# Routing steps at fixed items of the maxima, and GpSimd's work of a turn in another order

**Profiler page.** One profiled execution on the slowest core, in us unless ns is written; L12 is line 12 of the kernel. 1 busy time (PEld: TensorE's weight loads), 2 busy tenths in 40 slices (PEclk: granted clock), 3 DMA queues, 4 the chain that ended last, 5 costly groups with the idle time before them and its releaser, 6 DMA issues. The chain is left out here.

```text
span 4520.5 us, 62875 instructions
## 1 busy us (share of the span) xinstructions
PE 3080.6 (68%) x18225; PEld 1645.4 (36%) x18225; DVE 2331.7 (52%) x4204; ACT 1317.5 (29%) x2210; POOL 1684.6 (37%) x1993
## 2 busy tenths in 40 slices
PE   1466665555776768777776777686876728988880
PEld 1233233332333333333333333333333316656650
DVE  3355654332765556566665655565655634333333
ACT  0132233341233223233332322232332214333330
POOL 0000000002235353444444443535344447777770
PEclk9787786665887777787788877777777759898885
DMA  3454442544423233232323232322323223333337
GB/s 63 100 105 108 101 102 95 143 120 93 72 49 71 50 65 59 60 65 60 65 59 64 58 65 44 69 51 65 59 59 65 46 66 93 92 92 93 91 85 297
DMA packets 321968, 368.34 MB, mean 81 GB/s; under 512 B 85279, under 2 KB 253908, under 8 KB 318533
## 3 DMA queue, kind: packets, MB, share of 16 engines
q1 hardware_dynamic: 277185, 322.81, 32.0%
q0 software_dynamic: 33856, 34.20, 2.6%
q10 hardware_dynamic: 10788, 9.82, 0.7%
HBM read 207.23 MB, written 121.45 MB: 73 GB/s over the span
## 5 line engine op out<-in xcount | busy, mean ns | idle before, releaser
L1480 DVE TENSOR_REDUCE a_maxima<-psum 128x1 f32<-128x512 f32 (+4 forms) x1353 | 856.0, 645 | 441.9 <-PE psum L1755 221.3
L1426 ACT ACTIVATE a_probs<-psum 128x516 f32<-128x516 f32 (+5 forms) x1152 | 632.7, 596 | 1124.4 <-PE psum L1778 660.2
L1751 PE MATMUL psum<-a_split 96*128 96x512 bf16 (+3 forms) x1584 | 557.9, 396 | 466.4 <-DVE a_maxima L1480 459.9
L2058 POOL DMA_INDIRECT scratch_slots<-e_outs,e_x x544 | 533.7, 981 | 147.0 <-issue 125.3
L1348 POOL DMA_INDIRECT scratch_sorted<-a_copies,a_to_row x514 | 498.6, 970 | 163.8 <-issue 163.8
L1778 PE MATMUL psum<-a_biased 99*128 99x258 bf16 (+5 forms) x2304 | 513.5, 332 | 14.0 <-issue 14.0
L1751 PEld LDWEIGHTS psum<-a_split 96*128 96x128 bf16 x1584 | 160.8, 107 | 960.6 <-DVE a_maxima L1480 721.6
L1796 PE MATMUL psum<-a_probs,a_values 128*32 128x258 f32 (+4 forms) x4608 | 449.2, 465 | 0.1
L1345 POOL TENSOR_TENSOR a_passed<-a_passed 128x1 f32<-128x1 f32 x33 | 6.4, 194 | 1051.3 <-DVE a_to_row L1644 1051.3
L1275 POOL MEMSET a_values<- 128x512 f32 x2 | 1.1, 526 | 976.8 <-POOLq L129 976.8
L1778 PEld LDWEIGHTS psum<-a_biased 99*128 99x128 bf16 (+1 forms) x2304 | 258.4, 117 | 196.9 <-issue 134.4
(11 more groups left out here) (285 smaller groups left out, 4620.1 us busy)
## 6 DMA issues: line engine op xcount, KB each, us to landing
pixels<-x SPq DMA_DIRECT2D x224, 190.8 KB
a_biased<-a_split SPq DMA_DIRECT2D x33, 1154.2 KB, 8.2
a_split<-scratch_parts SPq DMA_DIRECT2D x204, 128.2 KB, 4.9
e_up<-scratch_up SPq DMA_DIRECT2D x138, 170.0 KB
scratch_parts<-a_parts SPq DMA_DIRECT2D x34, 577.1 KB, 4.2
e_x<-scratch_sorted SPq DMA_DIRECT2D x138, 132.0 KB
scratch_zh<-n_rows SPq DMA_DIRECT2D x33, 544.0 KB, 6.1
a_zh<-scratch_zh SPq DMA_DIRECT2D x33, 544.0 KB, 3.9
```

Of the source, the lines that this page charges most:

```text
L1426: act.activation(pr[(2 * x + half) % RING][0:keys, :, 0:n], psum[0:keys, b:b + 2, 0:n], ACT.Exp, scale=HD ** -0.5)\
L1480: dve.tensor_reduce(to, got, AX_X, ALU.max).then_inc(max_taken, 1)
L1751: ins = pe.matmul(bank[b][:, a * n:(a + 1) * n], x[0:SPLIT, h + a, P * tile:P * (tile + 1)], x[0:SPLIT, NH + (h + a) // 2, first:first + n ...
L2058: pool.indirect_dma_start(dram["slots"], bass.IndirectOffsetOnAxis(slots[r][:, a, :], 0), outs[r][:, a * D:(a + 1) * D], None, bounds_chec ...
```

**Starting point.**

| what | before |
|---|---|
| time, median of 3 runs | 4510.43 us (4486.71 to 4532.7) |
| profiled execution: its own time, its span | 4522.35 us, 4520.5 us |
| busy share of PE, DVE, ACT, POOL | 68%, 52%, 29%, 37% |
| idle time of VectorE at the logits, ended by GpSimd's roots | 322.2 us in 33 waits, the longest 23.0 us |
| first and last logits of the 33 | 1229.0 and 3656.9 us, 75.9 us from one to the next in the mean |
| granted TensorE clock, 2000 to 2073 us, and 2387 to 2460 us | 0.74, 0.85 of full speed |
| VectorE busy in the same stretches of 73 us | 42.93 us, 42.29 us |

**Task.**

```python
scores = jnp.einsum('bhtd,bhsd->bhts', q, k) / jnp.sqrt(jnp.float32(HD))
scores = jnp.where(causal[None, None], scores, jnp.float32(-1e+30))
att = jax.nn.softmax(scores, axis=-1)
y = jnp.einsum('bhts,bhsd->bhtd', att, v).transpose(0, 2, 1, 3).reshape(Bx, Tx, Cx)
x = x + y @ wo.T
flat = _rmsnorm(x, ln2_w).reshape(-1, Cx)
probs = jax.nn.softmax(flat @ router_w.T, axis=-1)
tp, ti = jax.lax.top_k(probs, TOPK)
tp = tp / (jnp.sum(tp, axis=-1, keepdims=True) + 1e-09)
...
for e in range(NE):
    hh = jax.nn.silu(flat @ w1[e].T) * (flat @ w3[e].T)
    out = out + weights[:, e:e + 1] * (hh @ w2[e].T)
```

**Change tried.** Routing steps get fixed items: the guess item 4, the logits item 8, the rows item 34. The logits wait for the scaled roots instead of the roots. GpSimd's turn becomes: roots and scaling of image k-1, the 16 DMAs of image k-2, the split of image k+2, the low halves of image k-1. Behind the last turn both remaining images and the last tokens follow. Here is the diff:

```diff
--- before.py
+++ after.py
@@ -946,40 +946,41 @@
 
 
 ROUTED = """power mean halved guess logit best gap mark mark_max first rest best2 mark2 mark2_weigh mark2_max second both
-    counts offsets base sum share plus weight1 weight2 slots slot_step pick place rows""".split()
-ROUTE_ACTS = "square exp high0 high1 exp2".split()
+    counts offsets base sum share plus pick place weight1 weight2 slots slot_step rows""".split()
+ROUTE_ACTS = "square exp exp2 high0 high1".split()
 ROUTE_POOLS = ("half " + " ".join(f"square_{a} product_{a} factor_{a} root_{a + 1}" for a in range(3)) + " scaled flat based low").split()
-ROUTE = """square power mean halved guess logit best gap exp high mark mark_max first rest best2 exp2 mark2 mark2_weigh mark2_max
-    second both rank counts offsets places base sum share plus weight1 weight2 slots slot_step pick place rows""".split()
+ROUTE = """square power mean halved guess logit best gap exp mark mark_max first rest best2 exp2 mark2 mark2_weigh
+    mark2_max second both rank counts offsets places base sum share plus pick place high weight1 weight2 slots
+    slot_step rows""".split()
 
 
 
 ROOT_BITS = 0x5F3759DF
 
 
+
+
+ROUTE_AT = dict(zip(ROUTE, [0, 1, 2, 3, 4, 8, 9, 10, 10] + list(range(11, 16)) + [15] + list(range(16, 22)) +
+                    [22, 22, 22] + list(range(23, 29)) + list(range(29, 35))))
+
+
 def routing_order(order):
 
 
-
-    steps, ranked, mixed, pause = list(ROUTE), [], [], 0
+    of_ranks = [("route", x) for x in ("counts", "offsets", "places")]
+    ranked, mixed, item = [], [], -1
     for x in order:
-        if ranked and x[0] in SHARED_KINDS:
+        if x[0] in SHARED_KINDS or x[0] == "max":
             mixed += ranked
             ranked = []
         mixed.append(x)
         if x[0] != "max":
             continue
-        mixed += ranked
-        ranked = []
-        if pause:
-            pause -= 1
-        elif steps:
-            step = steps.pop(0)
-            mixed.append((step, 0) if step == "rank" else ("route", step))
-            pause = step in ("square", "guess", "exp2")
-            if step == "rank":
-                ranked = [("route", steps.pop(0)) for _ in range(3)]
-    assert not steps and not ranked
+        item += 1
+        for y in ROUTE:
+            if ROUTE_AT[y] == item and ("route", y) not in of_ranks:
+                mixed.append((y, 0) if y == "rank" else ("route", y))
+                ranked = of_ranks if y == "rank" else ranked
     return mixed
 
 
@@ -1304,7 +1305,7 @@
             split_up(Image(0, 0), 6)
             split_up(Image(0, 1), 12)
 
-            def route(m, rows, tiles):
+            def scale(m, rows, tiles):
 
                 def of(ap):
                     return ap[0:rows, 0:tiles]
@@ -1334,12 +1335,17 @@
                 pool.tensor_tensor(f, x, to_all(rstd_scaled, rows, tiles, D), ALU.mult).then_inc(route_pools, 1)
                 first = zh[m.slot][0:rows, 0:tiles, XL:ZH]
                 pool.tensor_tensor(first, first, x, ALU.add).then_inc(route_pools, 1)
+
+            def split_copies(m, rows, tiles):
+
                 pool.wait_ge(route_acts, act_done(m, "high1"))
                 c = copies[0:rows, :, 0:tiles, :]
                 f = bass.AP(x_flat, 0, [[TILES * D, rows], [0, 2], [D, tiles], [1, D]])
                 pool.tensor_tensor(c[:, :, :, D:2 * D], f, c[:, :, :, 0:D], ALU.subtract).then_inc(route_pools, 1)
 
-                after("low")
+            def send(m, rows, tiles):
+
+                pool.wait_ge(route_pools, pool_done(m, "low"))
                 pool.wait_ge(routed, done(m, "rows"))
 
                 pool.tensor_tensor(passed[:, 0:1], passed[:, 1:2], passed[:, 1:2], ALU.add)
@@ -1351,18 +1357,26 @@
 
             def turn(i, k, alone):
                 now, _, later, _, before = turn_images(i, k)
-
+                if not alone:
+                    scale(before, P, TILES)
+                    if copied_before(before):
+                        send(Image(i, k - 2), P, TILES)
                 split_up(later, now.times(len(SHARED), PROLOGUE_SHARED))
                 if not alone:
-                    route(before, P, TILES)
+                    split_copies(before, P, TILES)
 
             for k in range(2):
                 turn(0, k, k == 0)
             with pool.Fori(1, images // 2) as i:
                 for k in range(2):
                     turn(i, k, False)
-            route(END, P, TILES)
-            route(LAST, images, 1)
+            scale(END, P, TILES)
+            send(Image(images // 2, -2), P, TILES)
+            split_copies(END, P, TILES)
+            send(END, P, TILES)
+            scale(LAST, images, 1)
+            split_copies(LAST, images, 1)
+            send(LAST, images, 1)
             pool.wait_ge(scattered, 16 * (2 * TILES * images + 2))
 
         @block.scalar
@@ -1545,7 +1559,7 @@
                     dve.tensor_tensor(of(rstd).bitcast(I32), of(root_guess), of(halved).bitcast(I32), ALU.subtract)\
                        .then_inc(routed, 1)
                 elif step == "logit":
-                    dve.wait_ge(route_pools, pool_done(m, "root_3"))
+                    dve.wait_ge(route_pools, pool_done(m, "scaled"))
                     dve.tensor_tensor(lg, xt[m.slot][0:rows, 0:tiles, D:XL], all_experts(rstd), ALU.mult)\
                        .then_inc(routed, 1)
                 elif step == "best":
```

**After the run.** The kernel now needs 9.2% more time.

The kernel became slower: 4917.31 us (median of 4 runs, 4906.46 to 4936.42) against 4501.30 us of the kernel before (median of 4 runs, 4486.71 to 4532.7), a ratio of 1.092 with a 95% interval of 1.085 to 1.099.

The account below looks back on a forecast made before the run. VectorE, TensorE and ScalarE walk one fixed order, so an early VectorE wait holds the turn. About 9 us more over 31 turns (280 us) plus 10 us at the end gave 4790 us, 8 in 10 between 4690 and 4920 us.

Parts of the forecast that it names:

- the wait moves from the logits to the first "turn" product: VectorE, early in each turn: the 17.3 us from guess to product, waiting at the logits, goes; the product waits for GpSimd's split.
- 31.4 us pass from VectorE's guess of the roots to that product: Each turn, guess to first "turn" product: 6.2 us to sum's end, 20.5 us to first split, 4.7 us for two split operations.
- 55.3 us remain from the product to the next guess: VectorE's rest of each turn: some 55.3 us stay of 56.1 us, with the guess one item earlier; a turn would be 86.7 us.
- TensorE, idle for longer, gets a higher clock: In the rest of each turn: a higher granted clock takes 2 us off, giving about 85 us a turn.
- one more group of copies at the end stands partly in the path: Behind the last turn: one more group of copies, 20.5 us, stands partly in the path, counted as 10 us.
- The sum: Over 31 turns: about 85 us each, 9 us above the 75.9 us mean, makes 280 us, plus 10 us behind the last.
- The strongest way to be not slower: Rest shrinks to about 44 us by a higher clock: turn 75.5 us, about 4500 us; within 1% 0.04, faster 0.04.

**Why the prediction was right, and where its sum was off.**

The main cause of the measured 416 us is the 16 indirect copies, by which GpSimd sends an image's tokens to the experts, ahead of GpSimd's split of queries and keys. VectorE's first "turn" product of each turn writes the buffer that the split reads, so it may write only when the split has read it, and the copies, 1.27 us each, hold GpSimd for 20.3 us first. With the split put ahead of the copies and nothing else undone, the kernel took 4287.43 us where the change took 4917.31 us; of these 630 us, 623.6 us are that product's wait, 20.8 us in each of 30 turns. With 8 of the copies ahead it took 4620.61 us. With a second buffer for the products, and the copies left ahead of the split, it took 4248.13 us.

The prediction named this wait and its parts beforehand. Its sum fell short: 4790 us were forecast, and 4917.31 us lie 127 us above that and only 2.7 us inside the range, so that the range held is in part luck.

Point by point:

- That the wait moves from the logits to the first "turn" product: right. VectorE's idle time at the logits fell from 322.2 to 38.6 us, and at the product it rose from 9.6 to 845.4 us.
- That 31.4 us pass from VectorE's guess of the roots to that product (6.2 us of roots and scaling, 20.5 us of copies, 4.7 us of the split): right, 31.5 us in the turn read, and 32.0 us in the mean of the 30 turns with copies ahead.
- That 55.3 us remain from the product to the next guess, less 2 us for a higher clock: this is the mis-sized term. The rest took 56.6 us in the turn read and 58.6 us in the mean of 30 turns (53.0 to 61.3), so a turn was 89.8 us (the mean of the first 31 steps from logits to logits) and not 85 us. The 55.3 us came from a single turn of the kernel before, one of its shortest: there the rest was 56.1 us, and over 30 turns it was 55.0 to 70.3 us, 64.4 us in the mean. The mean would not have served either: with it the same sum gives some 93 us a turn. The change did shorten the rest, from 64.4 to 58.6 us, and which part of it does that was not tried. In the mean of 29 turns VectorE was busy for 39.7 us of the rest where it had been for 43.8 us, and the granted clock in the rest was 0.83 where it had been 0.79.
- That TensorE, idle for longer, gets a higher clock, worth the 2 us: not so. No row stood behind this term. With the split ahead of the copies, with half of the copies ahead of it and with all of them, the time from the guess to the product was 11.2, 21.5 and 31.3 us in the mean, the rest 58.5, 59.2 and 58.6 us, and the granted clock in the rest between 0.81 and 0.84 each time. So a longer pause gave nothing back. Stretches of the trace after (us, then busy time of PE, PEld, DVE, ACT and POOL, granted clock, DMA share, GB/s; core 0) show one pause:

```profile
2457.50:2460.00 2.50, 2.50 (x22) 1.10 (x19) 1.85 (x3) 1.76 (x3) 1.80 (x10) 1.00 0.20 44
2460.00:2462.50 2.50, 0.50 (x4) 0.11 (x2) 0.23 (x1) 0.13 (x1) 2.34 (x4) 1.00 0.00 0
...
2465.00:2467.50 2.50, 0.00 (x0) 0.00 (x0) 0.00 (x0) 0.00 (x0) 1.89 (x3) 0.59 0.08 27
2467.50:2470.00 2.50, 0.00 (x0) 0.00 (x0) 0.00 (x0) 0.00 (x0) 1.89 (x3) 0.50 0.08 27
...
2485.00:2487.50 2.50, 0.00 (x0) 0.00 (x0) 0.00 (x0) 0.00 (x0) 2.50 (x2) 0.50 0.00 0
2487.50:2490.00 2.50, 1.69 (x3) 0.80 (x4) 2.16 (x5) 0.07 (x1) 2.42 (x3) 0.50 0.00 0
2490.00:2492.50 2.50, 2.50 (x12) 0.51 (x10) 1.36 (x1) 1.70 (x3) 2.42 (x2) 0.50 0.01 3
2492.50:2495.00 2.50, 2.50 (x19) 0.77 (x15) 1.91 (x3) 1.37 (x2) 1.49 (x1) 0.95 0.12 37
```

  TensorE's work ends in the row at 2460.00 and the clock is at 0.50 (1.2 GHz) from the row at 2467.50 on. When TensorE starts again behind the pause, its first rows run at 0.50, and the row at 2492.50 is back at 0.95. The Trainium skill says in "TensorE: Matmul & The Clock Gate", section "Part 1: The HAM clock gate (the "warmup" mystery)", that "the default state is throttled, and activity releases the throttle"; these rows agree. So some 5 us behind the pause ran at the lower level. The kernel before pays much the same behind its shorter pause, where TensorE starts again at 2387.72 after 13.8 us:

```profile
2386.00:2388.50 2.50, 0.79 (x3) 0.38 (x4) 1.67 (x5) 0.00 (x0) 2.15 (x6) 0.50 0.05 20
2388.50:2391.00 2.50, 2.50 (x6) 0.86 (x6) 2.50 (x4) 0.68 (x2) 0.96 (x1) 0.50 0.84 154
2391.00:2393.50 2.50, 2.50 (x13) 0.66 (x13) 0.71 (x2) 2.13 (x4) 0.30 (x1) 0.60 1.10 116
```

- That one more group of copies at the end stands partly in the path, counted as 10 us: right in kind, and 16.5 us. From the last but one logits to the last it is 34.75 us before (3622.18 to 3656.93) and 51.25 us after (4001.84 to 4053.09). VectorE waits there until the group has been read:

```profile
4025.77 0.21 DVE L1616 RECIPROCAL a_copies<-a_weight_sum 128x8 f32<-128x8 f32 x1 [16.63 <-DMA scratch_sorted<-a_copies,a_to_row]
```

- The sum: 9 us per turn were forecast, 85 us against a mean of 75.9 us from logits to logits. That mean holds the short last step of 34.75 us; the first 31 steps were 77.2 us in the mean before and 89.8 us after, 12.6 us more. So the turn was forecast 4.8 us too short and its base 1.3 us too short, and the two errors partly cancel. 31 times 12.6 us and the 16.5 us at the end are the 407 us between the first and the last logits, where 290 us were forecast. (4790 us are these 290 us on about 4500 us, not on the table's 4510.43 us.)
- The strongest way to be not slower was a rest that shrinks to the 44 us of VectorE's busy time by a higher clock. The rest stayed at 58.6 us, at a granted clock of 0.83.
- What the prediction did not see: the fixed items are a gain. With GpSimd in its old order and the fixed items alone the kernel took 4353.93 us, 151 us less than the 4505.1 us of the kernel before beside it. With the new order, but the split ahead of the copies, it is 4287.43 us. What the roots first and the later sending are worth apart was not tried. The change as it stands covers these gains, 218 us together, with the 630 us of the copies.

What is open: what sets the time of the rest. In the kernel before the guess moves inside the turn. From guess to guess three turns in a row took 73, 88 and 65 us (its guesses start at 2370.58, 2443.81, 2531.44 and 2596.06 us), but from logits to logits the same three took 73.4, 78.5 and 74.7 us. Ahead of the late guess three small steps of VectorE took 5.20, 1.81 and 1.70 us, and 0.16 us each ahead of the next one; the wait at the logits behind it was 4.55 us and not 15.43 us. The granted clock was also lower in the long turn (0.76 from 2460 to 2533, 0.85 from 2387 to 2460), but which causes which was not tried.

**What to carry to other kernels.**

When work on a helper engine is put in another order, look up who waits for each piece that now comes later: freeing a buffer counts as such a piece, as much as a result does. A wait that is taken away at one point of an in-order list counts only up to the next wait behind it, so take the sum to that one (here from the guess to the first "turn" product, 31.5 us against 17.3 us). Long work that nobody waits for at once, as the 20.3 us of copies, belongs behind the work that frees a buffer; or a second buffer takes the wait away, which was worth 669 us here. A term of a sum should come from several turns and not from one: the same stretch took 55.0 to 70.3 us over 30 turns of the kernel before.

**What the runs showed of the hardware.**

Some small operations of VectorE waited for whole operations of GpSimd. With the routing steps at fixed items and GpSimd in its old order, VectorE's steps ahead of the roots meet GpSimd's split. From the timeline of VectorE in that run:

```profile
2431.35 4.10 DVE L1549 TENSOR_SCALAR a_mean<-a_square_sum 128x8 f32<-128x8 f32 x1
...
2435.83 1.81 DVE L1552 TENSOR_SCALAR a_halved<-a_mean 128x8 int32<-128x8 int32 x1
...
2438.03 1.70 DVE L1556 TENSOR_TENSOR a_rstd<-a_root_guess,a_halved 128x8 int32<-128x8 int32 x1
```

and from that of GpSimd in the same run:

```profile
2433.05 2.36 POOL L1298 TENSOR_TENSOR a_parts<-a_by_cos,a_by_sin 96x1026 bf16<-96x1026 f32 x1
2435.49 2.13 POOL L1300 TENSOR_TENSOR a_rest<-a_qk,a_parts 96x1026 f32<-96x1026 f32 x1
2437.58 2.12 POOL L1301 TENSOR_TENSOR a_parts<-a_qk,a_parts 96x1026 bf16<-96x1026 f32 x1
```

The three steps end at 2435.45, 2437.64 and 2439.73 us, each within 0.04 us of the end of one of GpSimd's three operations (2435.41, 2437.62, 2439.70). In the changed kernel, where GpSimd is idle at that time, the medians of the same steps are 0.160, 0.160 and 0.157 us. The Trainium skill says in "SBUF — State Buffer", section "Who interferes with whom", that VectorE and GpSimd share a pair of ports, and that where instructions of both need it, the one that issues first holds it for its whole length while the other is blocked; these rows agree with it. The guess had a median of 1.698 us in the kernel before, and the three steps took 140.7 us in all there against 17.0 us in the changed kernel; so the changed order takes this clash away as well. What that is worth in time was not measured.
